# A macaron block on eight cores: load order, the order of the first weight products, exponentials and the last expert's products are rearranged

## The diff under test

The arrays of constants and of first parameters are loaded in two parts each, what the first products need ahead of the rest, and the weights of the first two experts one expert at a time, `W2` first. The input and the output have the layout of the on-chip tile in the device's memory. TensorE has 32 blank products at the start where it had 54; the folded bias goes ahead of the transposes, the gate product and the second fold behind the first expert's up products. The high and low parts of the first hidden chunk are made from PSUM, not from the copy `h32`, and VectorE makes the low part of the first expert's `W1`, which GpSimd did. The three exponentials that have moved are issued on ScalarE behind a unit of a later expert. The last expert's down product of the second layer runs tile by tile into banks 6 and 7, and each tile is added and stored by itself.

```diff
@@ -56,10 +56,11 @@
 
-K1, K1_ALL = columns(("ident", P), ("shift", 320), ("neg", P), ("qlo", 1), ("klo", 1), ("klo0", 1), ("qbias", 1),
-                     ("kbias", 1), ("pad", 1), ("order", EXPERTS), ("head", 4))
+K1, K1_ALL = columns(("ident", P), ("qlo", 1), ("klo", 1), ("klo0", 1), ("qbias", 1),
+                     ("kbias", 1), ("pad", 1), ("order", EXPERTS), ("head", 4), ("shift", 320), ("neg", P))
 P1, P1_ALL = columns(("w_in", P), ("w_gate", EXPERTS), ("b_in", 1), ("b_gate", EXPERTS), ("b1", EXPERTS * HT),
                      ("w_out", P), ("b2t", PAIR), ("b_out", P))
+K1_FIRST, P1_FIRST = K1["shift"].start, P1["w_out"].start
 P2, P2_ALL = columns(("bo", P), ("rel", CLIP + 1), ("wv", P),
...
@@ -238,7 +244,7 @@
 
-        BLANKS = (36, 18)
+        BLANKS = (26, 4, 2)
         BLANKS_BEHIND = {1: 5, 2: 4, 3: 4}
@@ -306,22 +312,33 @@
         PIECE = EPP * HID
-        NEXT_PIECE = (0, 1, 4)
+        NEXT_PIECE = (0, 2, 4)
 
...
 
+        def expert(e):
+            return slice(e * HID, (e + 1) * HID)
+        def act_w1_hi_of(act, e):
+            act.wait_ge(s_st1_first if e == 0 else s_st1[0], 16)
+            act.activation(weights[:, 0, expert(e)], stage[:, 0, expert(e)], ACT.Identity).then_inc(s_hi, 1)
         def act_w1_hi(act, k):
             act.wait_ge(s_st1[k], 16)
-            act.activation(weights[:, 0, piece(k)], stage[:, 0, piece(k)], ACT.Identity).then_inc(s_hi, 1)
-        def pool_w1_lo(pool, k):
-            pool.wait_ge(s_hi, k + 1)
-            for half in range(2):
-                cols = slice(k * PIECE + half * PIECE // 2, k * PIECE + (half + 1) * PIECE // 2)
-                ins = pool.tensor_tensor(weights[:, 1, cols], stage[:, 0, cols], weights[:, 0, cols], ALU.subtract)
-            ins.then_inc(s_lo, 1)
+            act.activation(weights[:, 0, piece(k)], stage[:, 0, piece(k)], ACT.Identity).then_inc(s_hi, EPP)
+        def dve_w1_lo_first(dve):
+            dve.wait_ge(s_hi, 1)
+            dve.tensor_tensor(weights[:, 1, expert(0)], stage[:, 0, expert(0)], weights[:, 0, expert(0)],
+                              ALU.subtract).then_inc(s_lo_first, 1)
+        def pool_w1_lo(pool, e):
+            pool.wait_ge(s_hi, e + 1 if e < EPP else (e // EPP + 1) * EPP)
+            pool.tensor_tensor(weights[:, 1, expert(e)], stage[:, 0, expert(e)], weights[:, 0, expert(e)],
+                               ALU.subtract).then_inc(s_lo, 1)
 
@@ -329,7 +346,9 @@
             b = fold_bank(e)
-            if e % EPP == 0:
+            if e == 0:
+                pe.wait_ge(s_st2_first, 16)
+            elif e == 1 or e % EPP == 0:
                 pe.wait_ge(s_st2[e // EPP], 16)
@@ -349,9 +368,10 @@
 
-        B2_BANK = 7
+        B2_BANK = 5
 
         def pe_fold_bias(pe):
+            pe.wait_ge(s_fold_in, 16)
             wait_bank(pe, B2_BANK)
@@ -392,6 +412,7 @@
         INPUT_AT = {1: 4, 2: 5}
+        EXP_BEHIND = {(1, 0, 1, 1): 0, (1, 1, 0, 1): 1, (2, 1, 2, 0): 1}
 
@@ -476,8 +497,11 @@
                 cols, width = tokens_of(n, c), width_of(n, c)
-                if n == 1 and c == 0 and e % EPP == 0:
-                    pe.wait_ge(s_lo, e // EPP + 1)
+                if n == 1 and c == 0:
+                    if e == 0:
+                        pe.wait_ge(s_lo_first, 1)
+                    else:
+                        pe.wait_ge(s_lo, e)
                 if e == 0:
@@ -490,7 +514,28 @@
 
+            def last_down(c, e):
+                q = c * EXPERTS + e
+                hi, lo = mid_of(mid_hi, n, q, 0, HT), mid_of(mid_lo, n, q, 0, HT)
+                for k in range(len(PARTS[n])):
+                    wait_part(pe, n, "hi", q, k)
+                    wait_part(pe, n, "lo", q, k)
+                for t in range(CHUNKS[n][c][1]):
+                    wait_bank(pe, 6 + t)
+                    o, cols = bank[6 + t][:, P * t:P * (t + 1)], slice(P * t, P * (t + 1))
+                    for ht in range(HT):
+                        m_h, m_l = hi[:, ht, cols], lo[:, ht, cols]
+                        pe.matmul(o, m_h, w2_hi[:, e, ht, :], start=(ht == 0), stop=False, skip_group_check=True)
+                        pe.matmul(o, m_h, w2_lo[:, e, ht, :], start=False, stop=False, skip_group_check=True)
+                        ins = pe.matmul(o, m_l, w2_hi[:, e, ht, :], start=False, stop=(ht == HT - 1),
+                                        skip_group_check=True)
+                    ins.then_inc(s_last_tile[t], 1)
             def down(c, e):
+                if (n, c, e) == (2, 1, EXPERTS - 1):
+                    last_down(c, e)
+                    return
                 s, q = e % 2, c * EXPERTS + e
@@ -514,18 +559,20 @@
                 pe_blank(pe, BLANKS[0])
+                pe_fold_bias(pe)
                 pe.wait_ge(s_k1, 16)
+                pe_ffn_transposes(pe, n, 0)
+                pe_blank(pe, BLANKS[1])
                 pe.wait_ge(s_p1, 16)
-                pe_ffn_transposes(pe, n, 0)
                 pe_ffn_hidden(pe, n, 0)
-                pe_blank(pe, BLANKS[1])
                 pe_fold(pe, 0)
-                pe_ffn_gate(pe, n, 0)
-                pe_fold(pe, 1)
-                pe_fold_bias(pe)
+                pe_blank(pe, BLANKS[2])
             for c in range(CH):
...
                     up(c, e)
+                    if (n, c, e) == (1, 0, 0):
+                        pe_ffn_gate(pe, n, 0)
+                        pe_fold(pe, 1)
                     if e == ROUTE_AT[n, c]:
@@ -567,6 +614,12 @@
 
+        def act_first_hidden_hi(act):
+            act.wait_ge(F[1]["h_full"], 1)
+            act.activation(t_hi[:, tokens_of(1, 0)], bank[INPUT_BANKS[1, 0][1]], ACT.Identity,
+                           bias=b_in).then_inc(F[1]["hi_ready"], 1)
         def act_route_exp(act, n, c):
@@ -583,19 +636,22 @@
                 act.activation(ident_bf[:], ident, ACT.Identity)
-                act.activation(neg_bf[:], neg, ACT.Identity).then_inc(s_bf, 1)
+                act_ffn_transposed(act, n, 0)
+                act_w1_hi_of(act, 0)
                 act.wait_ge(s_p1, 16)
-                act_ffn_transposed(act, n, 0)
-                act_w1_hi(act, 0)
-                act_ffn_hidden_hi(act, n, 0)
+                act_first_hidden_hi(act)
                 act_fold(act, 0)
+                act_w1_hi_of(act, 1)
             for c in range(CH):
...
                     q = c * EXPERTS + e
-                    if n == 1 and c == 0 and e in NEXT_PIECE:
+                    if n == 1 and c == 0 and e and e in NEXT_PIECE:
                         act_w1_hi(act, NEXT_PIECE.index(e) + 1)
-                    if n == 1 and c == 0 and e < EXPERTS - 1:
+                    if n == 1 and c == 0 and 0 < e < EXPERTS - 1:
                         act_fold(act, e + 1)
+                    if (n, c, e) == (1, 0, 3):
+                        act.wait_ge(s_k2, 16)
+                        act.activation(neg_bf[:], neg, ACT.Identity).then_inc(s_bf, 1)
                     if e == ROUTE_AT[n, c] + 1:
@@ -624,14 +680,14 @@
                             act_ffn_hidden_hi(act, n, 1)
+                        if (n, c, e, k) in EXP_BEHIND:
+                            act_route_exp(act, n, EXP_BEHIND[n, c, e, k])
                     if (n, c, e) == (1, 0, 0):
+                        act_fold(act, 1)
+                        act_w1_hi(act, 1)
                         act_fold_bias(act)
...
                         act_ffn_transposed(act, 2, 1)
-                    if (n, c, e) == (1, 0, 0):
-                        act_route_exp(act, 1, 0)
-                    if (n, c, e) in ((1, 0, EXPERTS - 1), (2, 1, 1)):
-                        act_route_exp(act, n, 1)
                     if n == 1 and c:
@@ -656,6 +712,12 @@
                               ALU.subtract).then_inc(F[n]["lo_ready"], 1)
+        def dve_first_hidden_lo(dve):
+            dve.wait_ge(F[1]["hi_ready"], 1)
+            dve.scalar_tensor_tensor(out=t_lo[:, tokens_of(1, 0)], in0=bank[INPUT_BANKS[1, 0][1]], scalar=b_in,
+                                     in1=t_hi[:, tokens_of(1, 0)], op0=ALU.add,
+                                     op1=ALU.subtract).then_inc(F[1]["lo_ready"], 1)
 
@@ -726,6 +788,14 @@
                 q, (t0, tiles) = c * EXPERTS + e, CHUNKS[n][c]
+                if (n, c, e) == (2, 1, EXPERTS - 1):
+                    dve.wait_ge(f["added"], q)
+                    for t in range(tiles):
+                        dve.wait_ge(s_last_tile[t], 1)
+                        dve.scalar_tensor_tensor(out=X[:, t0 + t, :], in0=bank[6 + t][:, P * t:P * (t + 1)],
+                                                 scalar=route[:, t0 + t, e:e + 1], in1=X[:, t0 + t, :],
+                                                 op0=ALU.mult, op1=ALU.add).then_inc(s_last_added[t], 1)
+                    return
                 dve.wait_ge(f["dn_full"], q + 1)
@@ -747,10 +817,12 @@
                 finish(dve_layer_norm(dve, *CHUNKS[n][0], f["xn_ready"]))
+                dve_fold_bias(dve)
+                dve_w1_lo_first(dve)
```

(72 more changed lines are left out.)

## What the kernel has to compute

```python
def ffn(x, W_in, b_in, W_gate, b_gate, W1, b1, W2, b2, W_out, b_out):   # 8 experts, D_MOE 512
    t = (x @ W_in + b_in).reshape(B * S, 128)
    probs = softmax(t @ W_gate + b_gate)
    topv, topi = top_k(probs, 2)
    route = zeros_like(probs).at[arange(N)[:, None], topi].set(topv / sum(topv))
    mid = relu(einsum('nd,edh->neh', t, W1) + b1)
    eout = einsum('neh,ehd->ned', mid, W2) + b2
    return einsum('ne,ned->nd', route, eout).reshape(B, S, 128) @ W_out + b_out

x = x + 0.5 * ffn(layernorm(x), ...)                # x is (4, 1024, 128)
x = x + attention(layernorm(x), ...)                # 16 heads of 8, causal, scores scaled by distance
x = x + 0.5 * ffn(layernorm(x), ...)                # the same weights again
```

## The kernel as it stood

| | before |
|---|---|
| median of 3 runs (lowest to highest) | 277.71 us (277.36 to 278.22) |
| the profiled execution: its own time | 276.54 us |
| its span on the slowest core, from the first to the last instruction | 274.8 us |
| spans of the 8 cores | 272.9 to 274.8 us |
| granted TensorE clock | 0.994 to 1.000 of full speed |
| busy: TensorE / weight load / VectorE / ScalarE / GpSimd | 252.7 / 190.1 / 228.3 / 200.0 / 83.7 us |
| moved by DMA | 6.94 MB |

### Its profile

The page is one execution under the profiler, slowest core; times in us unless marked ns, Lnnn a source line. Parts: engine busy times, 40 slices in busy tenths (PEclk is TensorE's granted clock), DMA queues, the critical chain, the costliest instruction groups (busy, mean ns, idle before and its releaser), DMA issues.

```text
span 274.8 us, 7747 instructions; the slowest of 8 cores (272.9 to 274.8 us)
## 1 busy us (share of the span) xinstructions
PE 252.7 (92%) x3014; PEld 190.1 (69%) x3040; DVE 228.3 (83%) x676; ACT 200.0 (73%) x376; POOL 83.7 (30%) x105
## 2 busy tenths in 40 slices
PE   8899899999999999997899798969999999999994
PEld 4576677776577766763567575746777769987893
DVE  3476999998789999998967879898778658877974
ACT  2378999887999889958486446445667788976980
POOL 6153003000014006435999624333346002200000
PEclk9999999999999999999999999999999999999999
DMA  7995000000000000000000000000000000000000
GB/s 142 242 342 178 4 1 2 2 0 2 1 2 0 4 2 0 4 0 2 0 4 2 1 2 4 0 2 2 1 2 2 2 4 2 0 4 19 2 2 19
DMA packets 3219, 6.94 MB, mean 25 GB/s; under 512 B 240, under 2 KB 1904, under 8 KB 3184
## 3 DMA queue, kind: packets, MB, share of 16 engines
q1 hardware_dynamic: 3184, 6.45, 8.3%
HBM read 6.19 MB, written 0.26 MB: 23 GB/s over the span
## 4 chain that ended last, share of the span: by engine, by line
PE 50%; DVE 26%; ACT 9%; issue 6%; DMA 5%; SPq 4%; DVEq 0%; ACTq 0%
DVE mid_lo L723 7%; PE PS L1288 7%; DMA stage_km<-w 5%; PE PS L1270 5%; PE PS L506 4%; PE PS L490 4%; PE PS L508 4%; PE PS L509 4%; ACT shared L616 4%; PE PS L491 4%; PE PS L489 3%; PE PS L1273 3%; DVE X L733 3%; PE PS L1234 3%; DVE shared L1403 2%
## 5 line engine op out<-in xcount | busy, mean ns | idle before, releaser
L616 ACT ACTIVATE shared<-PS,par 128x512 f32<-128x512 f32 (+1 forms) x128 | 73.0, 599 | 7.1 <-PE PS L491 4.9
L723 DVE TENSOR_TENSOR mid_lo<-shared,mid_hi 128x512 bf16<-128x512 f32 (+1 forms) x96 | 69.6, 732 | 9.9 <-ACT mid_hi L623 4.5
L1316 ACT ACTIVATE PT<-PS 128x512 f32<-128x512 f32 x80 | 45.1, 596 | 31.5 <-PE PS L1273 18.9
L506 PE MATMUL PS<-weights,mid_hi 128*128 128x128 bf16 x384 | 66.0, 219 | 0.8 <-DVE X L733 0.8
L508 PE MATMUL PS<-weights,mid_hi 128*128 128x128 bf16 x384 | 65.9, 219 | 0.0
L509 PE MATMUL PS<-weights,mid_lo 128*128 128x128 bf16 x384 | 65.9, 219 | 0.0
L619 ACT ACTIVATE mid_hi<-PS,par 128x512 bf16<-128x512 f32 x64 | 47.1, 736 | 0.0
L490 PE MATMUL PS<-t_lo,weights 128*128 128x512 bf16 (+1 forms) x128 | 41.7, 326 | 1.1 <-issue 0.5
L491 PE MATMUL PS<-t_hi,weights 128*128 128x512 bf16 (+1 forms) x128 | 41.7, 326 | 0.0
L489 PE MATMUL PS<-t_hi,weights 128*128 128x256 bf16 (+1 forms) x115 | 36.9, 321 | 3.8 <-ACT shared L616 1.9
L506 PEld LDWEIGHTS PS<-weights,mid_hi 128*128 128x128 bf16 x384 | 37.6, 98 | 3.1 <-DVE X L733 1.0
(11 more groups left out here) (169 smaller groups left out, 464.1 us busy)
## 6 DMA issues: line engine op xcount, KB each, us to landing
stage_km<-w SPq DMA_DIRECT2D x8, 512.0 KB, 12.7
par<-p SPq DMA_DIRECT2D x1, 904.5 KB, 13.1
X<-x SPq DMA_DIRECT2D x2, 256.0 KB, 7.5
c<-k SPq DMA_DIRECT2D x1, 297.0 KB, 3.2
out<-X SPq DMA_DIRECT2D x2, 128.0 KB, 2.0
par<-p SPq DMA_DIRECT2D x1, 236.5 KB, 5.5
```

The costliest lines, as they stand in the source:

```text
L506: pe.matmul(o, m_h, w2_hi[:, e, ht, :], start=(ht == 0 and t == 0), stop=False, skip_group_check=True)
L616: act.activation(units_of(n, c, q, ht, ht + 1)[:, 0, :], bank[ht][:, 0:width], ACT.Relu, bias=b1[:, HT * e + ht:HT * e + ht + 1]).then_inc ...
L723: dve.tensor_tensor(lo, units, hi, ALU.subtract).then_inc(f["lo_dve"], 1)
L1316: act.activation(PT[:, i % RING, :, :], bank[4 + i % 2].rearrange("p (j q) -> p j q", j=4), ACT.Exp).then_inc(a["exp_done"], 1)
```

## On the chip

Change in run time: -1.6%.

| | before | changed |
|---|---|---|
| times | 277.36 to 278.22 us, median 277.80 of 4 | 272.46, 274.25, 272.99 us |
| ratio to before | 1 | 0.9839 (95% interval 0.9813 to 0.9866) |
| the profiled execution: time / span | 276.54 / 274.8 us | 272.46 / 270.6 us |
| busy: TensorE / weight load / VectorE / ScalarE / GpSimd | 252.7 / 190.1 / 228.3 / 200.0 / 83.7 us | 252.1 / 189.1 / 229.5 / 200.6 / 83.5 us |
| chain that ended last: TensorE / VectorE / ScalarE | 50 / 26 / 9% | 71 / 16 / 5% |

The ratio stands for 4.5 us. A fourth execution, at a lower granted clock on four cores, is left out of it; with that one the median is 273.62 us.

What follows compares the result with a forecast made beforehand. TensorE, busy 39.29 of 40 us from 30 to 70 us, was to hand on the gain: start 4.1 - 0.8 for VectorE + exponential 0.6 + end 1.0 = 4.9 us, from 277.7 to 272.8 us, range 270.8 to 275.2.

Steps and rivals of the forecast that it cites:

- the start: Start of the kernel: first up product near 12.3 us instead of about 16.5; 4.1 us gone, less 0.8 us for VectorE.
- the exponentials: Second chunk's exponential, which stops ScalarE for 1.36 us: issued later it gives back about 0.6 us, as VectorE then waits somewhat.
- the end: Last down product and final addition: banks of its own and a store by tile give 1.0 us.
- 0.8 us off for VectorE: From 30 to 70 us: VectorE, busy for 38.52 us, has little slack and may hold back part of the gain.
- the 2.1 us that are only moved: At the start: gate product and second fold, 2.1 us together, only go behind the first up products, so are no gain.
- 2.6 + 0.4: At the start: 2.6 us of blank products gone, perhaps 0.4 us by the input's layout and the high part from PSUM.
- The danger named: At the start: fewer blanks, TensorE's clock at half, first two experts' products (about 10 us) take twice as long; slower: chance 0.04.
- The 281 us: Whole kernel's time, about 281 us, if TensorE's clock is granted at half for a while at the start.

## Review

### Why the time came out as forecast, although two of its three parts did not

The time lay within the range, 272.5 to 274.3 us for a forecast of 272.8. But the sum got there by luck, by two errors that cancel: the start was forecast at 3.3 us and gave 0.4 us, less than the runs can tell from nothing, the exponentials at 0.6 us and gave about 3, and only the end, forecast at 1.0 us, gave about what was said. Of the 4.5 us that the ratio of 0.9839 stands for, 3.5 us are gone when the two exponentials of second chunks are put back (ratio 0.9967).

**The start: the head start is real and is lost before 47 us.** The forecast was that the first up product starts 4.2 us earlier, that TensorE bounds the first chunk and hands on 3.3 us. The first of these came true on most cores: in the median the weights of the first up product are loaded at 12.5 us for 16.5. On the slowest core, which sets the time, it is 2.6 us (13.82 for 16.41): there the first expert's weights were used only from 11.69 us, and VectorE then made two low parts in a row. The head start ended in next to nothing: on the slowest cores the two kernels are level at 47.7 and 53.8 us, and the kernel before with only the exponentials and the end changed took 273.1 us (ratio 0.9852), as much as with the new start (0.9839).

The step that failed is that TensorE, because it is busy for 39.29 of 40 us from 30 to 70 us, hands the gain on. The kernel before had VectorE busy for 38.52 of the same 40 us, and 2.1 us of its time between 24 and 27 us were waits; the forecast took 0.8 us off for VectorE where it should have taken all. Once TensorE and ScalarE came earlier, VectorE was the limit: from 14 to 47 us of the changed kernel TensorE's products waited four times, 2.1 us in all, each time for a low part from VectorE and never for GpSimd. From the first low part of expert 0 to that of expert 4 VectorE took 25.5 us before (20.97 to 46.45), waits included, and 27.4 us after (19.33 to 46.69), with next to no waits. The forecast named VectorE as the engine that might hold back part and had its price wrong. Its count of the start was loose as well: 4.2 us less the 2.1 us that are only moved leaves 2.1 us, where the sum goes on with 2.6 + 0.4 = 3.0.

**What filled VectorE was not mainly its own work but instructions held up by GpSimd.** VectorE and GpSimd in the timeline of the changed kernel:

```profile
20.94 3.16 POOL L340 TENSOR_TENSOR weights<-stage_km,weights 128x512 bf16<-128x512 f32 x2 [5.81 <-ACT weights L330]
21.33 1.15 DVE L737 TENSOR_TENSOR oh<-c,rt 128x32 f32<-128x32 f32 x1
22.41 0.68 DVE L785 TENSOR_TENSOR mid_lo<-shared,mid_hi 128x512 bf16<-128x512 f32 x1
23.01 1.11 DVE L752 TENSOR_TENSOR rt<-top 128x4 f32<-128x4 f32 x1
```

and two of the same VectorE instructions once GpSimd's operations are cut to 8 columns:

```profile
21.43 0.19 DVE L738 TENSOR_TENSOR oh<-c,rt 128x32 f32<-128x32 f32 x1
21.53 0.68 DVE L786 TENSOR_TENSOR mid_lo<-shared,mid_hi 128x512 bf16<-128x512 f32 x1
22.14 0.15 DVE L753 TENSOR_TENSOR rt<-top 128x4 f32<-128x4 f32 x1
```

A subtraction on 4 columns takes 0.15 us alone and 1.11 us when it begins under GpSimd's low part; it ends at 24.12 us, as GpSimd does (20.94 + 3.16 = 24.10). There are six such places between 21 and 43 us in the changed kernel, and they cost 5.6 us: 27.4 us with them, 21.8 us (19.42 to 41.21) without. In the kernel before only three lie in that stretch, for 2.4 us (1.23 for 0.69, 1.44 for 0.60 and 2.26 for 1.28), and three more lie ahead of it, of 0.5 us at 12.88 us and 0.9 us each at 17.60 and 18.70 us, where VectorE was later waiting anyway. So the stretch of the kernel before is 21.0 us of work, 2.1 us of waits and 2.4 us of hold-ups, that of the changed kernel 21.8 us of work and 5.6 us of hold-ups. The Trainium skill (SBUF — State Buffer, Who interferes with whom) says that a VectorE instruction with two SBUF inputs contends with a GpSimd instruction that reads SBUF, that the lock on the shared ports is exclusive, and that the order of issue decides who blocks. The trace agrees: the instruction held up ends with GpSimd's, and a fold, which reads PSUM and only one SBUF operand, was not held up when it began under GpSimd's low parts in the kernel before, 0.69 us as elsewhere:

```profile
25.18 2.28 POOL L323 TENSOR_TENSOR weights<-stage_km,weights 128x512 bf16<-128x512 f32 x2 [5.44 <-ACT weights L316]
25.62 0.69 DVE L348 SCALAR_TENSOR_TENSOR weights<-PS,weights 128x512 bf16<-128x512 f32 x1 [1.63 <-ACT weights L343]
```

That this is the cause, and not a companion of it, was tried. With GpSimd's low parts of experts 2 to 7 cut to 8 columns each (expert 1's low part read in their place), the changed kernel took 270.1 us, ratio 0.9740, 2.7 us less; the kernel before took 276.7 us, ratio 0.9994, no less that the interval (0.9980 to 1.0008) could tell. The medians over the eight cores of each profiled execution (us) show where the head start goes:

| | before | changed | before, GpSimd's parts cut | changed, GpSimd's parts cut |
|---|---|---|---|---|
| weights of the first up product loaded | 16.5 | 12.5 | 16.7 | 12.6 |
| first low part of expert 0 | 21.0 | 18.0 | 19.5 | 18.1 |
| first low part of expert 4 | 45.8 | 45.4 | 43.1 | 40.0 |

The changed kernel is 3.0 us ahead at expert 0 and 0.4 us at expert 4; with the cut it is 1.4 us and 3.1 us. Worked out from the ratios, and taking the parts to add up, the start is worth 1.1% (0.9740 / 0.9994 against 0.9852), or 3.0 us, without those operations, and 0.1% with them (0.9839 against 0.9852). So the forecast of 3.3 us was nearly the size of the gain that TensorE could have had; GpSimd's hold on VectorE took it. VectorE's own work grew by 0.8 us in that stretch (21.8 for 21.0 us), which is small beside that: with the hold-ups gone VectorE kept pace. Which of the changes at the start makes the head start (loads, fewer blank products, moved folds, low parts from PSUM) was not separated.

**The exponentials: one was undersized, the other was left out.** The forecast took the first layer's wait, 1.36 us at 68 us, and counted 0.6 us, as VectorE would wait for the result in turn. No such loss shows: VectorE's next step on that result starts 0.04 us after the exponential ends (70.95 us), and from the fold at 54 us to the copy of the route rows ScalarE takes 24.8 us (53.82 to 78.62), where it took 26.3 before (53.84 to 80.16) and takes 26.3 again with the exponential put back (53.60 to 79.93): 1.5 us. The exponential of the second layer, which the diff moves too, was not looked up; it made ScalarE wait 2.29 us at 252 us, and from the issue of the first store to the last addition the kernel before takes 19.0 us (252.65 to 271.65), the changed one 17.0 (251.28 to 268.28), of which the exponential has 1.7: with both put back the stretch is 18.7 us (253.29 to 271.95). Together they are 1.5 + 1.7 = 3.2 us by the traces; putting both back cost 3.5 us by the ratios (0.9967 against 0.9839). **These two exponentials are the main cause of the measured gain.** Each was a wait for a chain of twelve small VectorE instructions interleaved with larger ones, and ScalarE's units for the next expert stood behind it in the program; in the changed kernel they run ahead of it without a wait. VectorE has no wait for the second layer's result either: its next step on it comes at 252.04 us, behind other work, and the exponential was done at 250.96.

**The end: right, for the reasons given.** The forecast was 1.0 us: the last product no longer waits for an addition, and each tile is added and stored by itself. From the end of the last low part to the last addition's end it was 2.74 us (269.52 to 272.26) and is 2.15 (266.48 to 268.63): 0.33 us because the product no longer waits for the addition of an earlier expert, and 0.26 us because one tile's addition remains behind it. The store then ends 1.97 us after the addition, where it took 2.54. Sum 1.2 us by the traces. The end was not run alone; with both exponentials put back the kernel was still 0.9 us faster than before, which holds the end and whatever the start gives.

**The danger named did not come, but the clock can fall.** The fear was that fewer blank products lower TensorE's clock. The granted clock was 1.00 in every stretch of the changed kernel's first 70 us. With the kernel before changed so that GpSimd zeroed 3072 columns first and made short low parts, TensorE idled from 7.7 to 10.3 us ahead of the transposes; the granted clock fell to 0.50 (1.2 GHz) from 12 to 16 us, and 18 blank products took 4.47 us for 2.61. The Trainium skill (TensorE: Matmul & The Clock Gate, What's actually happening) describes such a fall to half speed after idleness; the trace agrees on the level, 0.50. The first up product came 4.7 us later than with the same short low parts and no zeroing (21.5 for 16.8 us), of which the late transposes make 2.5 us (their copy at 11.55 for 9.09 us), and the kernel took 2.8 us more (279.5 for 276.7). In the changed kernel with the same two edits the granted clock was 0.50 only from 12 to 14 us, and the loss of 2.3 us (272.5 for 270.1) is no more than the late transposes (11.50 for 8.75 us). What was tried is TensorE left idle, not fewer blank products alone. The 281 us that went with the fear do not follow from its own figures: 10 us more on 272.8 would be 282.8.

### What to carry to other kernels

When two engines are both nearly full in a stretch, as TensorE and VectorE were here (39.3 and 38.5 of 40 us), do not count a head start of the one as gain before you have counted the slack of the other; here that was 2.1 us of waits, and instructions held up by a third engine took more than that. Read the markers on all cores: the time is that of the slowest, and here its head start was 2.6 us where the median core's was 4.0. Look up every wait of each instruction that a diff moves: here two short waits of ScalarE, 1.36 and 2.29 us, for a result that could come a unit later, were worth more than the whole rebuilt start. And before counting an engine's work, look for tiny VectorE instructions with a length of a GpSimd one: their cost goes with GpSimd's operation, not with their own size, and moves with the schedule.

### What the runs showed of the hardware that was not expected

- A VectorE add on 128x4 elements, 0.17 us alone, lasted 2.68 us under GpSimd's memset of 128x4096, which only writes; it ended at 7.64 us, the memset at 7.62. A multi-column normalisation (`xn`, one SBUF tensor in) was held up as well: 1.40 us for two at 41.42 us under GpSimd's low part, 0.59 us for the next two at 43.35 us.
- What a hold-up costs does not go with the size of the VectorE instruction: in the changed kernel the extra was 0.96 us on 32 columns, 0.96 us on 4 columns, and 0.93 us on 512 columns (1.62 for 0.69 us). It is not a constant either: at 26.78 us in the kernel before it was 0.54 us on 512 columns (1.23 for 0.69 us).
